# A fused attention and mixture-of-experts layer on one core: the top-8 and the weight sums of the routing move one step later, and one head normalisation moves ahead of the expert loop

### What is the reference?

```python
x = x + attn_a(layernorm(x))     # differential attention, 16 heads, x is (2, 1024, 128)
x = x + ffn(layernorm(x))        # mixture of experts
x = x + attn_b(layernorm(x))     # a second attention that mixes heads
x = x + ffn(layernorm(x))
return x

def ffn(x):                      # T = 2048 tokens, D = 128, E = 64 experts, F = 64, TOP_K = 8
    shared = silu(xf @ Ws_up) @ Ws_down
    aff = xf @ centroids.T
    _, idx = top_k(aff + expert_biases, 8)
    w = sigmoid(take_along_axis(aff, idx))
    w = w / (sum(w) + 1e-8)
    cw = zeros(T, E).at[..., idx].add(w)          # the gates
    h = silu(einsum('td,edf->etf', xf, W_up))
    y = einsum('etf,efd->etd', h, W_down)
    return shared + einsum('etd,te->td', y, cw)
```

### What was edited?

The items "top" and "sum" of the routing are moved one step later in several chunks (the two of chunk 3's gates in steps (2, 5) and (2, 6) go to (2, 6) and (2, 7); in steps (3, ..) and (5, ..) they go from 11 and 12 to 12 and 13). Since `low_on_pool` reads the table, the low part of step (0, 11) passes from VectorE to GpSimd. The last head normalisation on GpSimd is issued right behind its `output` instead of in step (0, 4).

```diff
--- before.py
+++ after.py
@@ -157,13 +157,13 @@
     NQ - 8: [("x_T", ("f", 0))], NQ - 7: [("affinity", 0)], NQ - 6: [("top", 0)], NQ - 5: [("sum", 0)], NQ - 3: [("gate_T", 0)],
 
     (0, 2): [("heads_T", 1)], (0, 4): [("proj", 1), ("stats", ("f", 1))], (0, 6): [("norm", ("f", 1))],
-    (0, 8): [("x_T", ("f", 1))], (0, 9): [("affinity", 1)], (0, 10): [("top", 1)], (0, 12): [("sum", 1)],
+    (0, 8): [("x_T", ("f", 1))], (0, 9): [("affinity", 1)], (0, 11): [("top", 1)], (0, 13): [("sum", 1)],
     (0, 14): [("heads", 1)], (0, 15): [("gate_T", 1)],
     (1, 2): [("heads_T", 2)], (1, 4): [("proj", 2), ("stats", ("f", 2))], (1, 5): [("y_T", 0), ("stats", ("b", 0))],
     (1, 6): [("norm", ("f", 2))], (1, 7): [("norm", ("b", 0))], (1, 8): [("x_T", ("f", 2))], (1, 9): [("affinity", 2)],
-    (1, 10): [("top", 2), ("heads_T", 3)], (1, 11): [("x_T", ("b", 0))], (1, 12): [("sum", 2), ("proj", 3), ("stats", ("f", 3))],
-    (1, 14): [("norm", ("f", 3))], (1, 15): [("gate_T", 2)],
-    (2, 1): [("x_T", ("f", 3))], (2, 4): [("affinity", 3)], (2, 5): [("top", 3)], (2, 6): [("sum", 3)], (2, 8): [("gate_T", 3)],
+    (1, 10): [("heads_T", 3)], (1, 11): [("x_T", ("b", 0)), ("top", 2)], (1, 12): [("proj", 3), ("stats", ("f", 3))],
+    (1, 13): [("sum", 2)], (1, 14): [("norm", ("f", 3))], (1, 15): [("gate_T", 2)],
+    (2, 1): [("x_T", ("f", 3))], (2, 4): [("affinity", 3)], (2, 6): [("top", 3)], (2, 7): [("sum", 3)], (2, 8): [("gate_T", 3)],
     (4, 1): [("sum", 5)], (4, 3): [("gate_T", 5)],
     (6, 1): [("sum", 7)], (6, 3): [("gate_T", 7)], (6, 7): [("y_T", 5)],
     (7, 5): [("y_T", 6)],
@@ -199,12 +199,13 @@
     if b == 0:
         also((n + 1, 9), ("stats", ("b", 2)))
     also((n + 1, 10), ("affinity", f))
-    also((n + 1, 11), ("top", f), ("x_T", ("f", f + 1)))
+    also((n + 1, 11), ("x_T", ("f", f + 1)))
     if b == 0:
         also((n + 1, 11), ("norm", ("b", 2)))
-    also((n + 1, 12), ("sum", f))
+    also((n + 1, 12), ("top", f))
     if b == 0:
         also((n + 1, 13), ("x_T", ("b", 2)))
+    also((n + 1, 13), ("sum", f))
     also((n + 1, 14), ("affinity", f + 1))
     also((n + 1, 15), ("gate_T", f))
     also((n + 1, 16), ("top", f + 1))
@@ -775,13 +776,10 @@
                     heads_norm(2 * NG - 3)
             for k in (2 * NG - 2, 2 * NG - 1):
                 output(k)
-                if k < 2 * NG - 1:
-                    heads_norm(k)
+                heads_norm(k)
             for g in range(2 * NCH * WIDES):
                 n, w = divmod(g, WIDES)
                 side((n, w))
-                if (n, w) == (0, 4):
-                    heads_norm(2 * NG - 1)
                 if g and low_on_pool(g - 1):
                     low(g - 1)
             if low_on_pool(2 * NCH * WIDES - 1):
```

### What does the profiler show before the change?

The page is one execution under the profiler, slowest core; times in us unless marked ns, Lnnn a source line. Parts: engine busy times, 40 slices in busy tenths (PEclk is TensorE's granted clock), DMA queues, the critical chain, the costliest instruction groups (busy, mean ns, idle before and its releaser), DMA issues.

```text
span 1080.8 us, 21671 instructions
## 1 busy us (share of the span) xinstructions
PE 1001.8 (93%) x8016; PEld 517.0 (48%) x8016; DVE 958.7 (89%) x1187; ACT 890.6 (82%) x1466; POOL 482.7 (45%) x892
## 2 busy tenths in 40 slices
PE   6389999999999999999999999999999999999998
PEld 3012222232222222222222236888777778787876
DVE  7799999999999999999999956989876978797665
ACT  4279999999999999999999987878865787688765
POOL 3363555455445645564555657443412331333331
PEclk9569999999999999999999999999999999999999
DMA  8911110111011011101110007585766566757773
GB/s 276 306 34 51 52 51 4 51 51 32 23 52 51 17 37 52 51 3 51 52 52 3 22 3 171 151 195 146 173 179 156 137 161 174 194 153 188 197 187 91
DMA packets 80474, 108.91 MB, mean 101 GB/s; under 512 B 23537, under 2 KB 33521, under 8 KB 80369
## 3 DMA queue, kind: packets, MB, share of 16 engines
q1 hardware_dynamic: 66336, 100.98, 35.0%
q10 hardware_dynamic: 14032, 6.55, 2.4%
HBM read 95.57 MB, written 11.93 MB: 99 GB/s over the span
## 4 chain that ended last, share of the span: by engine, by line
DVE 51%; PE 33%; ACT 5%; DMA 4%; issue 4%; SPq 1%; POOL 0%; ACTq 0%; DVEq 0%; POOLq 0%
DVE NEGMAX L1067 46%; PE PS L1458 9%; PE PS L1460 8%; PE PS L1459 8%; PE PS L1360 3%; ACT PR L860 2%; PE PS L1333 1%; DVE HF L1108 1%; DVE HL L1116 1%; DMA shift_d<-SHT 1%; DMA GATE<-gate_d 1%; ACT PS L957 1%; ACT HH L950 1%; PE PS L1239 1%; DVE XC L1014 1%
## 5 line engine op out<-in xcount | busy, mean ns | idle before, releaser
L1067 DVE TENSOR_REDUCE NEGMAX<-PS 128x1 f32<-128x1024 f32 x512 | 584.9, 1211 | 10.2 <-PE PS L1296 9.9
L860 ACT ACTIVATE PR<-PS 128x512 f32<-128x512 f32 x1024 | 539.0, 600 | 36.7 <-PE PS L1333 24.7
L1360 PE MATMUL PS<-PR,VG 128*32 128x256 f32 (+1 forms) x3840 | 321.9, 407 | 17.3 <-ACT PR L860 2.0
L1333 PE MATMUL PS<-QB,KB 32*128 32x512 bf16 x1024 | 260.1, 387 | 3.6 <-DMA QB<-shift_d 2.1
L1296 PE MATMUL PS<-KA,QA 32*128 32x512 bf16 x1024 | 204.6, 397 | 30.7 <-DVE NEGMAX L1067 22.5
L1108 DVE TENSOR_TENSOR HF<-PS,GATE 128x1024 f32<-128x1024 f32 x128 | 156.3, 1222 | 65.0 <-ACT PS L957 55.2
L957 ACT ACTIVATE PS<-PS 128x1024 f32<-128x1024 f32 x128 | 129.2, 1009 | 75.5 <-PE PS L1460 74.4
L1333 PEld LDWEIGHTS PS<-QB,KB 32*128 32x128 bf16 x1024 | 75.2, 91 | 240.5 <-ACT PR L860 138.7
L950 ACT ACTIVATE HH<-HF 128x1024 fp32r<-128x1024 f32 (+1 forms) x136 | 139.8, 1029 | 24.2 <-DVE HF L1108 23.1
L769 POOL TENSOR_TENSOR HL<-HF,HH 128x1024 fp32r<-128x1024 f32 (+1 forms) x31 | 66.8, 2154 | 165.5 <-ACT HH L950 165.5
L1360 PEld LDWEIGHTS PS<-PR,VG 128*32 128x32 f32 x3840 | 76.4, 108 | 130.7 <-issue 65.0
(11 more groups left out here) (186 smaller groups left out, 971.6 us busy)
## 6 DMA issues: line engine op xcount, KB each, us to landing
GATE<-gate_d SPq DMA_DIRECT2D x256, 256.0 KB, 4.2
QA<-q_stack SPq DMA_DIRECT2D x64, 128.0 KB, 2.6
QB<-q_stack SPq DMA_DIRECT2D x16, 256.0 KB, 3.0
KB<-k_stack SPq DMA_DIRECT2D x16, 256.0 KB, 3.0
KA<-k_stack SPq DMA_DIRECT2D x60, 64.0 KB, 2.4
q_stack<-PARTS SPq DMA_DIRECT2D x12, 256.0 KB, 4.4
k_stack<-PARTS SPq DMA_DIRECT2D x12, 256.0 KB, 4.2
RAWU<-in_L_ffn_W_up_dram ACTq DMA_DIRECT2D x4, 512.0 KB, 11.6
```

The costliest lines, as they stand in the source:

```text
L860: nc.scalar.activation(PR[:, s % PRING, r, :], PS[:, SCORE_BANK[n], :], ACT.Exp, scale=SCALE_A).then_inc(p_ready, 1)
L1067: nc.vector.tensor_reduce(NEGMAX[:, hs % 2, col:col + 1], PS[:, e:e + 2, :].rearrange("p b n -> p (b n)"), axis=AX_X, op=ALU.max, negate=T ...
L1333: mm(PS[:, SCORE_BANK[n], :], KB[strip, u, mt * P:(mt + 1) * P], QB[strip, u, half * BANK:(half + 1) * BANK], start=True, stop=True).then_ ...
L1360: last = mm(PS[STRIP * r:STRIP * (r + 1), 7, cols], VG[:, u, mt, r // 2, :], PR[:, s % PRING, r, cols], start=mt == 0, stop=mt == TB - 1 a ...
```

### How long did it take before?

| what | value |
|---|---|
| median of 3 runs | 1082.47 us (1080.81 to 1082.55) |
| the profiled execution | 1082.55 us, span 1080.8 us |
| PE busy | 1001.8 us (93%) |
| DVE busy | 958.7 us (89%) |
| ACT busy | 890.6 us (82%) |
| POOL busy | 482.7 us (45%) |
| L1420, the gate transposes | 32 instructions from 648.5 us on, 272 ns median |

### What did the forecast say?

TensorE was taken to set the end in the feed-forward stage. 0.7 + 2.0 + 2.8 + 1.4 - 2.8 = +4.1 us, plus 1.7 if chunk 2's clock falls: 1082.5 + 5 = 1087.5 us, range 1080.5 to 1091.5.

### Faster or slower?

Slower: a run takes 0.94% more time than it did.

The changed kernel took 1092.49 us (median of 6 runs, 1089.59 to 1095.60) where the kernel before took 1081.64 us beside it. The ratio is 1.0094, with a 95% interval of 1.0069 to 1.0117: 10.2 us slower on 1082. The ratios of this document are estimated from the single runs and not from the two medians, so they differ a little from the quotient of the medians (here 1.0100). The profiled execution took 1090.65 us with a span of 1088.8 us, 8.0 us longer than the span of before.

What follows compares the result with a forecast made beforehand.

Steps and rivals of the forecast that it cites:

- The main cause: Gate transpose L1420: TensorE, two or three 2.8 us steps ahead of VectorE, reaches it before the later sum's product exists.
- These waits: New TensorE waits at the gate transposes: 0.7 us in chunk 0, 2.0 in chunk 1, 2.8 more in chunk 2, 1.4 in chunk 5.
- The reason given beside them: The top-8, 2.0 us on VectorE mostly in idle time, would one step later lie where VectorE is busy.
- the wait added in chunk 2: Transpose started at 777.97 after 1.27 us of waiting; the product would now end at 780.7, so 2.8 us more.
- the low clock in chunk 3: After TensorE's 2.21 us wait, clock 0.68 and 0.50 for two 2 us slices, put at 1.7 us more.
- the gain in chunk 3: Normalisation no longer behind the top-8: TensorE's 2.21 us wait and low clock end, 3.9 us gained, less 1.1 us.
- the 1.1 us: Chunk 3: cost of its own later gate transpose, taken off the 3.9 us gained there.
- the head normalisation counted as free: Earlier heads_norm, with the low part moved to GpSimd, would free VectorE by about 1 us off the path.
- for the low clock too little was booked: 1.7 us more if chunk 2's longer wait lowers the clock as chunk 3's wait did.

### Why the prediction had the right sign and too small a size

The prediction said 1087.5 us, 5 us slower, with 1091.5 as its upper end. The kernel became 10.2 us slower (ratio 1.0094, 1.0069 to 1.0117).

**The main cause was foreseen and holds.** TensorE runs two to three steps ahead of VectorE. When the sum of the gates moves one step towards the gate transpose, TensorE stands at the transpose before GpSimd's product exists. The waits for this product were 1.3 us before and 9.6 us after, 8.3 us more in a profile whose span grew by 8.0 us. Putting only chunk 2's two items (the top-8 and the sum of the next chunk's gates) back in the changed kernel brought its ratio from 1.0094 to 1.0051. Moving only the sum there, with the top-8 left in its idle time, made the wait 3.52 us out of 1.27 and the kernel 0.28% slower (0.08 to 0.48).

**These waits were read well from the timeline of before.** Forecast and measured, in us: chunk 0 0.7 and 0.86, chunk 1 2.0 and 1.64, chunk 2 4.1 and 4.00, chunk 3 1.1 and 1.68, chunk 5 1.4 and 1.38. That is 8.0 us of added wait forecast for 8.3 measured; the closeness of the sum owes something to misses of 0.4 and 0.6 us in chunks 1 and 3 that cancel. The reason given beside them, that the top-8 leaves idle time, was the smaller half in chunk 2: with the sum alone moved the wait was already 3.52 of the 4.00 us. Two small slips of the working do not matter: the wait added in chunk 2 is 2.7 us by the times given for it (780.7 - 777.97) and was put down as 2.8, and the low clock in chunk 3 costs 1.64 us in the two slices named and 1.7 only with the one behind them, at 0.97.

**The step that failed first: the gain in chunk 3.** The prediction booked 3.9 us as gained there: the 2.2 us wait of TensorE for XC (the layer norm's output) and 1.7 us of low clock behind it. Less 1.1 us for chunk 3's later gate transpose, and with 1.4 us lost in chunk 5, the moved steps of chunks 3 and 5 together came out as -1.4 us. The kernel with only these steps moved was 0.11% slower (-0.04 to +0.26), about +1.2 us. The wait of 2.2 us did go, and the clock stood at 1.00 there. In its place came waits of 1.70 us at the transpose of chunk 3, 1.37 us at that of chunk 5 and 0.3 us before the affinity. Part of what the 1.1 us left out can be seen in the profile of the changed kernel. The sum of the gates (L1169) now stands behind a low part on VectorE that took 2.11 us, beside an addition on GpSimd, where the low part before it took 1.22:

```profile
861.98 1.22 DVE L1114 TENSOR_TENSOR HL<-HF,HH 128x1024 fp32r<-128x1024 f32 x1
...
865.85 1.30 POOL L760 TENSOR_TENSOR X<-X,BO 128x512 f32<-128x512 f32 x1
...
866.13 2.11 DVE L1114 TENSOR_TENSOR HL<-HF,HH 128x1024 fp32r<-128x1024 f32 x1
...
868.16 0.41 DVE L1169 TENSOR_REDUCE wsum<-SQ 128x4 f32<-128x256 f32 x1
```

That the one lengthened the other was not tested. In the kernel before, the sum was done ahead of this pair, and the long low part (1.85 us there) delayed no transpose. With the waits as they were measured the terms still give about -0.6 us, and the 1.8 us up to the measured +1.2 stay open. In the whole change the 3.9 us were not gained either: the waits for XC fell only from 3.5 to 2.4 us, and the low clock cost 3.4 us between 655 and 1075 us in both profiles, in other places.

**The second: the head normalisation counted as free.** It was put down as relief for VectorE off the path; VectorE's busy time was 958.7 us before and 959.6 after. The normalisation now stands on GpSimd ahead of the root that the next layer norm needs: in the changed kernel that root starts at 671.86 us and not at 669.36, VectorE waits 0.95 us for it, and TensorE 2.42 us for 1.33. Moved alone it cost 0.17% (0.01 to 0.32), about 1.8 us. The delay varies from profile to profile: with the normalisation in the new place TensorE's wait was 2.42, 2.33, 2.22 and, in one kernel, 1.47 us; the four kernels without it show 1.28 to 1.49 us.

**The third: for the low clock too little was booked, and some of the price stays open.** For the wait of 4 us in chunk 2 half of 1.7 us was put into the sum, and none for the others. Chunk 2's two items cost 0.43%, about 4.7 us, for 2.7 us of added wait. There the trace shows the difference: the clock stood at 0.65 and 0.50 in the two slices behind the wait, which cost (0.35 + 0.50) x 2 = 1.7 us. The added 2.5 us of chunks 0 and 1 came with 0.41% (0.22 to 0.60), about 4.4 us, and no low clock shows right behind these two waits. The 1.9 us between them stay open; the interval reaches down to 2.4 us.

Setting the parts against the forecast, in us: chunks 0 and 1 4.4 for 2.7, chunk 2 4.7 for 2.8 with half of 1.7 added, chunks 3 and 5 1.2 for -1.4, the head normalisation 1.8 for 0. These parts are known to within 2 or 3 us each, and add up to 12.1 where the whole is 10.2 (7.5 to 12.7).

**What stays open.** Moving the gate transpose of chunk 2 one step later in the changed kernel did not show whether the old distance of two steps is enough. It then waited only 1.2 us, but it shared its step and its PSUM bank with the transposes of XC, these waited 2.7 us for ScalarE to empty the bank, and the ratio stayed at 1.0091 (1.0071 to 1.0110). A place with no other item was not tried.

### What carries over to other kernels?

Where a software table places producer and consumer of a small side chain on engines that run at different distances ahead, count the distance between them in time on the consumer's engine, not in steps: here a step is 2.8 us, and one step less for the sum made a wait of 1.3 us one of 3.5 us, and of 4.0 us with the top-8 moved too. Slide the instructions by hand along the timeline before moving them; it gave five waits within 0.6 us. A job moved earlier on a helper engine is free only if nothing behind it in that queue is needed sooner. Book the length of a removed wait and the low clock behind it as two terms, and ask of both whether new waits elsewhere take their place: here two falls of the clock before became two falls after.

### What did the runs show of the hardware?

The granted clock of TensorE fell behind some waits and not behind others of the same length. Behind the wait of 2.2 us for XC in chunk 3 it fell in the profiles of all four kernels that have this wait (2.21 to 2.24 us), and in the kernel before it also fell behind a wait of 1.81 us for a DMA. In chunk 0 it fell to 0.50 behind a wait of 2.42 us in the changed kernel. It stayed at 1.00 behind one of 2.33 us at the same place in the kernel with chunk 2's two items put back, which differs only from chunk 2 on, and behind one of 2.22 us with the head normalisation alone moved:

```profile
676.00:678.00 2.00, 1.15 (x7) 1.06 (x8) 2.00 (x5) 0.07 (x1) 0.00 (x0) 1.00 0.73 160
678.00:680.00 2.00, 2.00 (x10) 1.50 (x8) 2.00 (x2) 1.97 (x3) 0.00 (x0) 1.00 0.29 89
```

Each fall in the loop cost about 1.7 us in the profiles of before and after, and the runs of one kernel, where there are nine or more, lie 6 to 8 us apart. The Trainium skill ("TensorE: Matmul & The Clock Gate", section "Part 1: The HAM clock gate") says that the gate has two levels, 1.2 and 2.4 GHz, and that where a change of level falls varies from run to run with the phase of the chip's own observation. The traces agree with the first: no slice of 2 us in the loop lies below 0.50, and values between 0.50 and 1.00 stand only where a low stretch begins or ends. With the second they are compatible, since the same place shows the fall behind 2.42 us and not behind 2.33, but no run here shows the phase.

Small operations on GpSimd took two lengths: the last one of the head normalisation (L706, 128x64) 1.36 us in the changed kernel and 0.30 us in the kernel with the gate transpose moved along, with the same code up to there.
